# Scaled one-hots, expert weights' casts and normalised rows of a two-layer attention and mixture-of-experts kernel put elsewhere

## The chip, the cores and the metric

One core of one Trainium2 chip runs the whole program. The metric is the device time of one execution in microseconds (us), the median of several runs.

## The reference

Two layers, each attention over a context and then a mixture of experts, on x of 32 x 128 tokens by 256, all in fp32. Each block is added to x.

```python
x = x + _L0_xattn_ref(_layernorm(x), ctx, ctx, mask, ...)
x = x + _L0_ffn_ref(_layernorm(x), router_w, router_b, w1, w3, w2)   # 4 experts, F = 1024
x = x + _L1_xattn_ref(_layernorm(x), ctx, ctx, ...)
x = x + _L1_ffn_ref(_layernorm(x), ..., gate_w, Wg, Wu, Wd, sWg, sWu, sWd)  # 8 experts and a shared one, 512

# _L0_ffn_ref
probs = softmax(xf @ router_w + router_b)
top_p, top_i = top_k(probs, 2)
gates = zeros((T, e)).at[arange(T)[:, None], top_i].add(top_p / sum(top_p))
h = silu(einsum('td,edf->etf', xf, w1)) * einsum('td,edf->etf', xf, w3)
out = einsum('te,etd->td', gates, einsum('etf,efd->etd', h, w2))

# _L1_ffn_ref
out = _swiglu(xf, sWg, sWu, sWd)
for e in range(8):
    out = out + w[:, e:e + 1] * _swiglu(xf, Wg[e], Wu[e], Wd[e])
```

## The kernel before

The program is a row of stages, each a block with its own code for every engine, and a barrier between blocks: attention of layer 0, router of layer 0, routed experts of layer 0, attention of layer 1, router, shared expert, routed experts of layer 1. Inside a block each engine runs its instructions in the order in which they are written, and waits on semaphores.

**Splitting.** Matmuls of the experts run in a one-pass format, so each fp32 operand is kept as a rounded high part and a low part (high pass, low pass, and the low part of the activations against the high weights). ScalarE makes a high part by a cast, VectorE the low part by `rest`, whole minus high (line 56). Weights are split in pieces of 128x1024: 16 pieces of gate and up (`raw` to `high` and `low`) and 8 of down (`raw_down` to `high_down` and `low_down`) in layer 0. `late_pieces` groups them by expert, 6 pieces for each of 4. `low` is written over `raw`, `high_down` over X.

**Router of layer 0.** VectorE computes softmax, top 2 and the slot of each token: slots are sorted by expert and cut in 67 tiles of 128 rows. Then the table is turned round (which token and which gate belongs to each slot) by 64 fp32 matmuls (L1171), one for each of 32 token tiles and both choices: `hot_row` is a one-hot of the row in the tile, `hot_tile` one-hots of the tile scaled by two fields of `meta`, the gate and the token's number (L1294, L1296). Both have 4 buffers: VectorE waits with step k for TensorE's step k - 4 (`hot_used`). ScalarE meanwhile casts the 16 pieces of gate and up (L1185), writes 32 tiles of normalised rows that SP's queue stores to `rows` (L1191, L1151), and casts the 8 down pieces (L1196). VectorE ends with the table's columns (`m_gate`, `m_place`) and the low parts of expert 0's 6 pieces. Then the block ends.

**Routed experts of layer 0.** Per tile: GpSimd gathers 128 rows by index, TensorE transposes them (L1421), ScalarE and VectorE split them, and for two halves u of F: gate product (L1439), silu on ScalarE (L1514), up product, product with silu on VectorE (`hid`, L1577), transpose of `hid` (L1465), its split (`hT_high` L1524, `hT_low`), down product; then scaling and a scatter-add. A half's transpose and down product come one half late. Tiles 0 to 3 are written out, the others run in a loop. After tiles 0 to 3 VectorE makes the low parts of the other 18 pieces, 5, 5, 4 and 4.

**Shared expert of layer 1.** 32 tiles of tokens, with one half each. `normalise(j)` on VectorE (L1331, L1333) writes the normalised rows of tile j twice, with gate and number behind, into `xin` (2 buffers); TensorE transposes them and GpSimd scatters them to `slots_in` by two indirect DMAs. VectorE's turn i is: normalise(i + 1), hT_low(i - 1), xT_low(i + 1), hid(i), y(i - 1). `over_shared` puts a low part of layer 1's weights between turns: 10 of gate and up behind pairs of turns 4 to 23, 7 of down behind single turns from 24 on.

## Time and profile before

| | us |
|---|---|
| Median of 3 runs | 2078.3 (2077.65 to 2078.89) |
| Profiled execution | 2079.75 |
| Its span, first to last instruction | 2078.0 |
| TensorE (PE) busy | 1859.4 |
| VectorE (DVE) busy | 1185.6 |
| ScalarE (ACT) busy | 837.3 |
| GpSimd (POOL) busy | 761.3 |
| Mean granted TensorE clock | 0.952 of full |

Busy times are unions of an engine's instructions. Registers, branches, semaphores and the issue of DMAs are not counted. In the row of a timeline `x16` says how many instructions are merged in it; `[1.50 <-DVE f0r_hT_low L56]` is the engine's idle time before it and what ended that. Names like `f0r_sg` are tiles: f0r for layer 0's routed experts, f1s for layer 1's shared one, r for a router, m for what a layer keeps. The granted clock is the share of TensorE's full 2.4 GHz, 0.50 being 1.2 GHz.

### The profile page before, as it was taken

What the parts mean: (1) busy time and instruction counts of PE and PEld (TensorE: products, weight loads), DVE (VectorE), ACT (ScalarE), POOL (GpSimd) and SP (SyncE); (2) the same over time, 40 slices, a digit from 0 to 9 for tenths busy, and PEclk for the clock granted to TensorE, in tenths of its full rate; (3) what the DMA queues carried; (4) which work ended last, traced back from release to release, by engine and by line L of the source; (5) the groups of instructions that cost most, each with busy time, mean ns of one, the idle gap of its engine ahead of it and who ended that gap; (6) DMA issues with size and microseconds to landing.
All of it is one profiled execution on the core that took longest, in us unless ns stands there. A gap on an engine that the chain in (4) does not pass through costs nothing. (4 is left out here: it accounts for less than half of the span.)

```text
span 2078.0 us, 49417 instructions
## 1 busy us (share of the span) xinstructions
PE 1859.4 (89%) x14556; PEld 1575.9 (76%) x14557; DVE 1185.6 (57%) x2863; ACT 837.3 (40%) x1757; POOL 761.3 (37%) x1292
## 2 busy tenths in 40 slices
PE   5999996769999999999976899999559979999997
PEld 4888884658888888888864677777447768888886
DVE  4788785965333333333335788887566655444443
ACT  2667665612222222222213666666432234222222
POOL 4877874013333333232321232332233323333333
PEclk9999998579999999999997999999779999999999
DMA  6511110201111111111114612111112223333332
GB/s 211 192 45 38 38 46 27 81 18 29 26 30 25 30 25 28 27 28 28 25 28 155 222 61 63 53 61 54 47 41 74 75 61 50 55 50 56 52 54 38
DMA packets 116454, 122.09 MB, mean 59 GB/s; under 512 B 21568, under 2 KB 105536, under 8 KB 116384
## 3 DMA queue, kind: packets, MB, share of 16 engines
q1 hardware_dynamic: 90224, 85.85, 13.2%
q0 software_dynamic: 26160, 35.34, 10.4%
q8 instruction: 40, 0.66, 0.1%
q14 instruction: 30, 0.25, 0.0%
HBM read 64.12 MB, written 48.63 MB: 54 GB/s over the span
## 5 line engine op out<-in xcount | busy, mean ns | idle before, releaser
L56 DVE TENSOR_TENSOR f0r_hT_low<-bank,f0r_hT_high 128x512 fp32r<-128x512 f32 x134 | 92.7, 692 | 324.6 <-ACT f0r_hT_high L1524 324.6
L1514 ACT ACTIVATE f0r_sg<-bank 128x512 f32<-128x512 f32 x134 | 80.2, 599 | 479.0 <-PE bank L1439 479.0
L732 ACT COPY a_weightsT<-bank 128x512 f32<-128x512 f32 x256 | 148.2, 592 | 108.8 <-PE bank L898 105.8
L1439 PE MATMUL bank<-high,f0r_xT_high 128*128 x536 | 180.7, 418 | 9.2 <-issue 8.6
L1439 PE MATMUL bank<-low,f0r_xT_high 128*128 x536 | 167.7, 394 | 0.0
L1439 PE MATMUL bank<-high,f0r_xT_low 128*128 x536 | 166.9, 392 | 0.0
L727 ACT ACTIVATE a_scores<-a_scores 128x512 f32<-128x512 f32 x256 | 161.0, 641 | 10.0 <-POOL a_scores L393 9.8
L898 PE MATMUL bank<-ident,a_scores 128*128 128x128 f32 x1024 | 155.4, 280 | 0.7 <-ACT a_kT L716 0.4
L393 POOL TENSOR_TENSOR a_scores<-a_scores,a_mx 128x512 f32<-128x512 f32 x128 | 131.9, 1041 | 46.4 <-DVE a_mx L514 46.2
L1514 ACT ACTIVATE f1r_sg<-bank 128x512 f32<-128x512 f32 x71 | 42.4, 598 | 247.7 <-PE bank L1439 247.7
L898 PEld LDWEIGHTS bank<-ident,a_scores 128*128 128x128 f32 x1024 | 116.4, 144 | 24.0 <-issue 20.6
L1687 POOL TENSOR_TENSOR f0r_turn_taken<-eps 128x1 f32<-128x1 f32 x67 | 12.9, 193 | 321.8 <-DVE f0r_index L1599 321.5
L910 PE MATMUL bank<-a_weightsT,a_vsb 128*32 128x128 f32 x2048 | 102.8, 283 | 25.0 <-ACT a_weightsT L732 12.9
L1688 POOL DMA_INDIRECT out<-f1r_y,f1r_index x71 | 112.9, 1590 | 33.4 <-issue 17.3
L56 DVE TENSOR_TENSOR f1r_hT_low<-bank,f1r_hT_high 128x512 fp32r<-128x512 f32 x71 | 49.1, 692 | 129.0 <-ACT f1r_hT_high L1524 129.0
L1688 POOL DMA_INDIRECT sums<-f0r_y,f0r_index x67 | 106.5, 1589 | 35.8 <-issue 35.5
L1439 PEld LDWEIGHTS bank<-low,f0r_xT_high 128*128 128x128 f32 x536 | 101.2, 189 | 22.9
L1439 PEld LDWEIGHTS bank<-high,f0r_xT_low 128*128 128x128 f32 x536 | 100.8, 188 | 23.3
L1322 POOL DMA_INDIRECT slots_in<-f1s_xin,m_slot x64 | 61.7, 965 | 124.4 <-DVE f1s_xin L1333 114.3
L1439 PE MATMUL bank<-high,f1r_xT_high 128*128 x284 | 96.7, 421 | 7.4 <-issue 6.8
L1577 DVE TENSOR_TENSOR f0r_hid<-bank,f0r_sg 128x512 f32<-128x512 f32 x134 | 92.0, 687 | 7.7 <-PE bank L1439 1.6
L406 POOL TENSOR_TENSOR a_nvar<-a_nmv,eps 128x1 f32<-128x1 f32 x64 | 12.2, 191 | 228.9 <-DVE a_nmv L554 228.9
(276 smaller groups left out, 4762.2 us busy)
## 6 DMA issues: line engine op xcount, KB each, us to landing
f1r_xin<-slots_in SPq DMA_DIRECT2D x71, 128.0 KB, 2.0
slots_in<-a_zeros SPq DMA_DIRECT2D x32, 258.0 KB, 2.7
a_ctxT<-ctx SPq DMA_DIRECT2D x64, 128.0 KB, 2.1
raw<-L_ffn_w SPq DMA_DIRECT2D x2, 4096.0 KB, 15.5
X<-a_xw SPq DMA_DIRECT2D x64, 128.0 KB, 2.0
sums<-a_xw SPq DMA_DIRECT2D x32, 128.0 KB, 1.8
raw_down<-L_ffn_w SPq DMA_DIRECT2D x1, 4096.0 KB, 18.2
rows<-r_rows SPq DMA_DIRECT2D x32, 128.0 KB, 1.7
```

Of the source, the lines that this page charges most:

```text
L56: return dve.tensor_tensor(out, whole, high.bitcast(F32), ALU.subtract)
L393: pool.tensor_tensor(s, s, m, ALU.subtract).then_inc(shifted, 1)
L727: act.activation(SM[:, p, j, :], SM[:, p, j, :], ACT.Exp, scale=1.0 if first else D ** -0.5).then_inc(probs, 1)
L732: act.copy(PTs[:, j % 2, :], PT[j % 2][:]).then_inc(pt_copied, 1)
L898: last = pe.transpose(PT[j % 2][:, x * P:(x + 1) * P], SM[:, p, j, x * P:(x + 1) * P], ident[:])
L910: last = pe.matmul(O[x * VROW:(x + 1) * VROW, j * P:(j + 1) * P], vsb[:, p, h, :], PTs[:, j % 2, x * P:(x + 1) * P], start=True, stop=True)
L1322: pool.indirect_dma_start(out=st["xs"], out_offset=bass.IndirectOffsetOnAxis(ap=st["slot"][:, which, t:t + 1], axis=0), in_=rows[:, slot, ...
L1439: last = pe.matmul(out, lhs(a, c), w(b, c), start=start and number == 0 and c == 0, stop=stop and number == 2 and c == chunks - 1)
L1514: act.activation(sg[:, r, :], Gb[r][:], ACT.Silu).then_inc(silu_done, 1)
L1577: dve.tensor_tensor(hid[:], Ub[r][:], sg[:, r, :], ALU.mult).then_inc(hid_ready, 1)
L1687: pool.tensor_tensor(turn_taken[:, p:p + 1], core.eps[:], core.eps[:], ALU.add).then_inc(turns, 1)
L1688: pool.indirect_dma_start(out=core.sums[moe.layer], out_offset=bass.IndirectOffsetOnAxis(ap=index[:, p:p + 1], axis=0), in_=y[:, p, :], in ...
```

## The change

Four things are moved. In layer 0's router VectorE writes a one-hot of the tile once (`hot_one`), and ScalarE scales it into the two fields of `hot_tile`; TensorE waits for `hot_scaled`. ScalarE's casts of weights leave their place ahead of the rows: the 6 pieces of expert 0 are cast behind the one-hots, the other 18 after tiles 0 to 3 of the routed stage, where VectorE's low parts stand already. VectorE's low part waits for the high part of its own piece. In the shared stage tile i + 2 is normalised at the end of turn i, where tile i + 1 was at the turn's start.

```diff
@@ -99,7 +99,8 @@
         if layer == 0:
             of = lambda e: [(False, 2 * e), (False, 2 * e + 1), (False, 8 + 2 * e), (False, 8 + 2 * e + 1),
                             (True, 2 * e), (True, 2 * e + 1)]
-            return [[(*piece, piece == of(e)[-1]) for piece in of(e)] for e in range(4)]
+            parts = [(*piece, piece == of(e)[-1]) for e in range(4) for piece in of(e)]
+            return [parts[a:b] for a, b in ((0, 6), (6, 11), (11, 16), (16, 20), (20, 24))]
         return [[(False, 5, False), (False, 13, True)], [(False, 6, False), (False, 14, True)],
                 [(False, 7, False), (False, 15, False), (True, 7, True)]]
 
...
@@ -1167,7 +1169,7 @@
             pe.matmul(TOTb[:, 0:nt * E], ones[:], flat, start=True, stop=True).then_inc(prefix, 1)
             if not second:
                 for k in range(2 * nt):
-                    pe.wait_ge(hot_ready, k + 1)
+                    pe.wait_ge(hot_scaled, k + 1)
                     pe.matmul(found[:, 0:2 * moe.tiles], hot_row[:, k % 4, :], hot_tile[:, k % 4].rearrange("p f s -> p (f s)"),
                               start=k == 0, stop=k == 2 * nt - 1).then_inc(hot_used, 1)
 
@@ -1180,7 +1182,7 @@
                 for which in range(3):
                     act.copy(core.shared(0, which), core.shared(None, which)).then_inc(shared_high, 1)
             act.wait_ge(core.experts_loaded, 48 * (moe.layer + 1))
-            for k in (0, 1, 2, 3, 4, 8, 9, 10, 11, 12) if second else range(16):
+            for k in (0, 1, 2, 3, 4, 8, 9, 10, 11, 12) if second else ():
                 high, low, raw = core.pieces(False)(k)
                 act.copy(high, raw).then_inc(core.high_ready[moe.layer], 1)
             if not second:
@@ -1191,9 +1193,16 @@
                     act.activation(rows[:, t % 4, :], core.X[:, t, :], ACT.Identity, bias=shift_by[:, 1, t:t + 1],
                                    scale=st["norm"][:, t, 2:3]).then_inc(rows_ready, 1)
                 act.wait_ge(rows_ready, nt)
-                for k in range(8):
-                    high, low, raw = core.pieces(True)(k)
-                    act.copy(high, raw).then_inc(core.down_high, 1)
+                for k in range(2 * nt):
+                    t, which = divmod(k, 2)
+                    act.wait_ge(hot_ready, k + 1)
+                    for field in range(2):
+                        last = act.activation(hot_tile[:, k % 4, field, :], hot_one[:, k % 4, :], ACT.Copy,
+                                              scale=st["meta"][:, t, which, field:field + 1])
+                    last.then_inc(hot_scaled, 1)
+                for down, k, last_of_expert in core.late_pieces(0)[0]:
+                    high, low, raw = core.pieces(down)(k)
+                    act.copy(high, raw).then_inc(core.high_ready[0], 1)
 
         @block.vector
         def _(dve):
@@ -1292,10 +1301,8 @@
                 if k >= 4:
                     dve.wait_ge(hot_used, k - 3)
                 dve.tensor_scalar(hot_row[:, k % 4, :], row_no[:], of_slot[:, 0, which, t:t + 1], None, ALU.is_equal)
-                for field in range(2):
-                    last = dve.tensor_scalar(hot_tile[:, k % 4, field, :], tile_no[:, 0:n], of_slot[:, 1, which, t:t + 1],
-                                             st["meta"][:, t, which, field:field + 1], ALU.is_equal, ALU.mult)
-                last.then_inc(hot_ready, 1)
+                dve.tensor_scalar(hot_one[:, k % 4, :], tile_no[:, 0:n], of_slot[:, 1, which, t:t + 1], None,
+                                  ALU.is_equal).then_inc(hot_ready, 1)
             dve.wait_ge(hot_used, 2 * nt)
             link(dve.tensor_copy(st["gate"][:], found[:, 0:n]))
             link(dve.tensor_copy(found_id[:], found[:, n:2 * n]))
@@ -1304,10 +1311,9 @@
             link(tt(found_id[:], found_id[:], cmp_tile[:, 0:n, 0], ALU.add))
             link(dve.tensor_scalar(found_id[:], found_id[:], -1.0, None, ALU.add))
             link(dve.tensor_copy(st["place"][:], found_id[:]))
-            dve.wait_ge(core.high_ready[0], 16)
-            dve.wait_ge(core.down_high, 8)
-            for down, k, last_of_expert in core.late_pieces(0)[0]:
+            for at, (down, k, last_of_expert) in enumerate(core.late_pieces(0)[0]):
                 high, low, raw = core.pieces(down)(k)
+                dve.wait_ge(core.high_ready[0], at + 1)
                 made_low = rest(dve, low, raw, high)
             made_low.then_inc(core.low_done[0], 8)
 
@@ -1366,7 +1372,7 @@
         Gb, Ub, HTb = core.bank[0:2], core.bank[2:4], core.bank[4:6]
         Yb, XTb = core.bank[6], core.bank[7]
 
-        late = core.late_pieces(moe.layer)
+        late = core.late_pieces(moe.layer)[1 - moe.layer:]
         if routed:
             late_high = sem("late_high")
             turns, gathering, x_in, meta_loaded = sem("turns"), sem("gathering"), [sem("x_in0"), sem("x_in1")], sem("meta_loaded")
@@ -1544,7 +1550,7 @@
 
             def body_and_highs(i, p):
                 body(i, p)
-                if moe.layer == 1 and isinstance(i, int) and i < len(late):
+                if isinstance(i, int) and 0 <= i < len(late):
                     for down, k, last_of_expert in late[i]:
                         high, low, raw = core.pieces(down)(k)
                         act.copy(high, raw).then_inc(late_high, 1)
@@ -1605,14 +1611,13 @@
 
             if not routed:
                 normalise(0, 0)
+                normalise(1, 1)
             if gathers:
                 next_index(0, 0)
                 next_index(1, 1)
             xt(0, 0)
 
             def body(i, p):
-                if not routed and within(i, 0, n - 1):
-                    normalise(i + 1, 1 - p)
                 if gathers and within(i, 0, n - 2):
                     next_index(i + 2, p)
                 for u in range(U):
@@ -1629,6 +1634,8 @@
                         if routed and not gathers and isinstance(i, int) and i == 1:
                             places()
                         result(i - 1, 1 - p)
+                if not routed and within(i, 0, n - 2):
+                    normalise(i + 2, p)
 
             def low(down, k, sem, count):
 
@@ -1643,18 +1650,11 @@
 
             def body_and_lows(i, p):
                 body(i, p)
-                if not isinstance(i, int) or not 0 <= i < 4:
+                if not isinstance(i, int) or not 0 <= i < len(late):
                     return
-                if moe.layer == 1:
-                    lows = late[i] if i < len(late) else []
-                    made = sum(len(pieces) for pieces in late[:i])
-                else:
-                    lows = [piece for pieces in late[1:] for piece in pieces][(0, 5, 10, 14)[i]:(5, 10, 14, 18)[i]]
-                for at, (down, k, last_of_expert) in enumerate(lows):
-                    if moe.layer == 1:
-                        made_low = low(down, k, late_high, made + at + 1)
-                    else:
-                        made_low = low(down, k, core.down_high, 8)
+                made = sum(len(pieces) for pieces in late[:i])
+                for at, (down, k, last_of_expert) in enumerate(late[i]):
+                    made_low = low(down, k, late_high, made + at + 1)
                     if last_of_expert:
                         made_low.then_inc(core.low_done[moe.layer], 8)
 
...
```

The order of ScalarE's instructions, from the exponential of layer 0's router to tile 0 of its routed experts, before:

```order
L1177 ACTIVATE r_big<-m_logits 128x128
L1185 CAST high<-raw 128x1024 x16
L1191 ACTIVATE r_rows<-X,r_shift_by,m_norm 128x256 x32
L1196 CAST high_down<-raw_down 128x1024 x8
L1080 UNCONDITIONAL_BRANCH
L1508 UNCONDITIONAL_BRANCH
L1519 CAST f0r_xT_high<-bank 128x256
L1514 ACT_TABLE_LOAD
L1514 ACTIVATE f0r_sg<-bank 128x512
L1519 CAST f0r_xT_high<-bank 128x256
L1514 ACTIVATE f0r_sg<-bank 128x512
L1524 CAST f0r_hT_high<-bank 128x512
```

And after, up to the rows that open the routed stage:

```order
L1179 ACTIVATE r_big<-m_logits 128x128
L1193 ACTIVATE r_rows<-X,r_shift_by,m_norm 128x256 x32
L1200 ACTIVATE r_hot_tile<-r_hot_one,m_meta 128x67 x128
L1205 CAST high<-raw 128x1024 x4
L1205 CAST high_down<-raw_down 128x1024 x2
L1081 UNCONDITIONAL_BRANCH
```

The 16 casts ahead of the rows are gone, 128 scaled copies stand behind them, and 6 casts end the block. Further on, ScalarE after the change, tile 0's last silu to tile 1's first:

```order
L1520 ACTIVATE f0r_sg<-bank 128x512
L1530 CAST f0r_hT_high<-bank 128x512
L1556 CAST high<-raw 128x1024 x4
L1556 CAST high_down<-raw_down 128x1024
L1520 ACTIVATE f0r_sg<-bank 128x512
```

Five casts now stand between tile 0's last `hT_high` and tile 1's first silu.

VectorE in the loop of the shared stage, from a turn's y over the low part to the next turn's hT_low, before:

```order
L1595 TENSOR_TENSOR f1s_y<-bank,X 128x256
L56 ISA
L56 TENSOR_TENSOR low<-raw,high 128x1024
L1711 REGISTER_ALU
L1711 COMPARE_AND_BRANCH
L1711 UNCONDITIONAL_BRANCH
L1711 ISA
L36 REGISTER_ALU
L1331 ISA x2
L1331 TENSOR_SCALAR f1s_xin<-X,m_norm 128x256 x2
L1333 ISA
L1333 TENSOR_SCALAR f1s_xin<-m_meta 128x2x2
```

And after:

```order
L1601 TENSOR_TENSOR f1s_y<-bank,X 128x256
L1337 ISA x2
L1337 TENSOR_SCALAR f1s_xin<-X,m_norm 128x256 x2
L1339 ISA
L1339 TENSOR_SCALAR f1s_xin<-m_meta 128x2x2
L56 ISA
L56 TENSOR_TENSOR low<-raw,high 128x1024
L1711 REGISTER_ALU
L1711 COMPARE_AND_BRANCH
L1711 UNCONDITIONAL_BRANCH
L1711 ISA
L56 TENSOR_TENSOR f1s_hT_low<-bank,f1s_hT_high 128x512
```

The normalise of the next-but-one tile now stands ahead of the low part instead of behind it; y and hT_low keep their places.

## Rows read from the trace of the kernel before

**Rows 1.** the page, busy time, share of the span and instructions of each engine
```profile
PE 1859.4 (89%) x14556; PEld 1575.9 (76%) x14557; DVE 1185.6 (57%) x2863; ACT 837.3 (40%) x1757; POOL 761.3 (37%) x1292
```

**Rows 2.** busy us (x instructions) by engine, clock, DMA, in three stretches
```profile
357.00:418.00 61.00, 42.56 (x132) 32.98 (x132) 57.15 (x257) 39.74 (x57) 0.35 (x2) 0.50 0.20 69
450.00:480.00 30.00, 28.17 (x172) 24.43 (x171) 23.92 (x36) 7.28 (x15) 8.41 (x11) 1.00 0.16 27
1530.00:1706.00 176.00, 161.85 (x960) 137.80 (x960) 112.42 (x238) 52.88 (x104) 61.74 (x64) 0.99 0.20 71
```

**Rows 3.** timeline, start of layer 0's router: start, us, engine, line, operands [idle]
```profile
358.50 15.22 ACT L1185 CAST high<-raw 128x1024 fp32r<-128x1024 f32 x16
...
373.62 2.07 ACT L1191 ACTIVATE r_rows<-X,r_shift_by,m_norm 128x256 f32<-128x256 f32 x4
...
375.83 0.28 DVE L1294 TENSOR_SCALAR r_hot_row<-r_row_no,r_of_slot 128x128 f32<-128x128 f32 x1
...
376.03 0.53 DVE L1296 TENSOR_SCALAR r_hot_tile<-r_tile_no,r_of_slot,m_meta 128x67 f32<-128x67 f32 x2
...
376.62 41.37 PE L1171 MATMUL bank<-r_hot_tile,r_hot_row 128*128 128x134 f32 x128 [11.76 <-DVE r_hot_tile L1296]
```

**Rows 4.** one line's instructions: ns min/median/max, first and last start
```profile
L1191 ACT ACTIVATE r_rows<-X,r_shift_by,m_norm x32: 583/585/602, 373.6 to 392.8; 128x256 f32<-128x256 f32 x32
...
L698 ACT ACTIVATE a_kT<-bank,a_bk x64: 359/364/372, 22.6 to 323.1; 128x128 f32<-128x128 f32 x64
...
L1177 ACT ACTIVATE r_big<-m_logits x2: 309/362/416, 358.3 to 1499.5; 128x128 f32<-128x128 f32 x1, 128x256 f32<-128x256 f32 x1
```

**Rows 5.** timeline, end of layer 0's router and start of its tiles
```profile
416.58 0.53 DVE L1296 TENSOR_SCALAR r_hot_tile<-r_tile_no,r_of_slot,m_meta 128x67 f32<-128x67 f32 x2
418.02 0.23 DVE L1300 COPY m_gate<-bank 128x67 f32<-128x67 f32 x1 [0.91 <-PE bank L1171]
...
419.57 4.63 DVE L56 TENSOR_TENSOR low<-raw,high 128x1024 fp32r<-128x1024 f32 x4
...
432.46 0.69 PE L1421 MATMUL bank<-ident,f0r_xin 128*128 128x128 f32 x2 [14.48 <-DMA f0r_xin<-rows,f0r_from_index]
```

**Rows 6.** timeline, layer 0's tiles 0 and 1
```profile
441.07 0.58 ACT L1524 CAST f0r_hT_high<-bank 128x512 fp32r<-128x512 f32 x1
...
443.07 4.62 DVE L56 TENSOR_TENSOR low<-raw,high 128x1024 fp32r<-128x1024 f32 x4
...
445.14 0.60 ACT L1514 ACTIVATE f0r_sg<-bank 128x512 f32<-128x512 f32 x1 [3.49 <-PE bank L1439]
...
446.96 0.62 PE L1439 MATMUL bank<-high_down,f0r_hT_high 128*128 x4
...
449.54 0.74 PE L1439 MATMUL bank<-high_down,f0r_hT_low 128*128 x4 [1.50 <-DVE f0r_hT_low L56]
```

**Rows 7.** waits from 1490 to 1720: total us, times, longest
```profile
PE bank L1421 <- DVE f1s_xin L1333: 27.5, 17, 15.5
```

**Rows 8.** timeline, two turns of the shared stage
```profile
1565.97 1.09 PE L1439 MATMUL bank<-high,f1s_xT_high 128*128 128x512 f32 x4
...
1570.88 1.09 PE L1439 MATMUL bank<-high,f1s_xT_high 128*128 128x512 f32 x4
...
1571.62 1.22 DVE L56 TENSOR_TENSOR low<-raw,high  x1
...
1573.62 0.44 PE L1421 MATMUL bank<-ident,f1s_xin 128*128 128x128 f32 x2 [0.75 <-DVE f1s_xin L1333]
1573.65 0.69 DVE L56 TENSOR_TENSOR f1s_hT_low<-bank,f1s_hT_high 128x512 fp32r<-128x512 f32 x1
...
1576.23 0.64 PE L1439 MATMUL bank<-high,f1s_hT_low 128*128 128x256 f32 x4
...
1576.71 1.09 PE L1439 MATMUL bank<-high,f1s_xT_high 128*128 128x512 f32 x4
```

**Rows 9.** rows of f1s_xin, the scatter's time from issue to landing
```profile
DMA to landing us min/median/max: 2.4/2.6/3.0
```

More of the change, by code:

```diff
@@ L1101, in router @@
             found, found_id = core.bank[4], sb("found_id", [P, moe.tiles])
+            hot_one, hot_scaled = sb("hot_one", [P, 4, moe.tiles]), sem("hot_scaled")
             hot_ready, hot_used, shift_ready = (sem(s) for s in ("hot_ready", "hot_used", "shift_ready"))
@@ L1767, in build @@
         core.experts_loaded = core.sem("experts_loaded")
-        core.low_done, core.down_high = [core.sem("low_done0"), core.sem("low_done1")], core.sem("down_high")
+        core.low_done = [core.sem("low_done0"), core.sem("low_done1")]
         core.high_ready = [core.sem("high_ready0"), core.sem("high_ready1")]
```

## The prediction

> **What bounds the kernel now.** I read the page first: TensorE is busy 89% of the span and no other engine over 57% [rows 1]. So an edit to VectorE or ScalarE pays only where TensorE waits for them. The table by stretches shows where that is. In layer 0's router (357 to 418 us) TensorE has little to do, at half its clock (0.50), VectorE is busy 57.15 us of 61 and ScalarE's work is on nobody's way [rows 2]. In layer 1's shared stage (1530 to 1706 us) TensorE is busy 161.85 us of 176 [rows 2]. The list of waits names one cause there: the transpose of the next tile (L1421) waits for its normalised rows (f1s_xin) 17 times, 27.5 us in all; the first wait, 15.5 us, is the router's own, which leaves 12.0 us for 16 waits, 0.75 us each [rows 7]. These two places are the two that the change touches on the path. The rest of the span is untouched and moves up with what comes before it.
>
> **Part 1, the one-hots.** Before, each of 64 steps takes VectorE three instructions; the loop runs from 375.83 to 416.58 + 0.53 = 417.11 us, 41.3 us / 64 = 0.645 us a step [rows 3, 5]. No wait is shown for VectorE there, TensorE follows it. After, VectorE writes hot_row and one unscaled hot_one; the two scaled copies are ScalarE's.
>
> When ScalarE can start: its order was 16 casts (15.22 us), then 32 rows. The rows run from 373.62 to 392.8 + 0.585 = 393.4 us, 19.8 us [rows 3, 4], paced by their buffers' 32 stores on SP's queue; the casts leave from ahead of them, so they start at about 358.5 us and end at 358.5 + 19.8 = 378.3 us. I leave their pace as it was. VectorE starts its one-hots at 375.8 us as before and fills the four buffers.
>
> What a step costs ScalarE: its 128x67 activation with one scale per partition is not in this trace. Nearest rows: 128x128 with one operand per partition, 364 ns; 128x128 and 128x256 without, 309 and 416 ns, so 0.84 ns a column; 128x256 with two, 585 ns [rows 4]. That gives 364 - 61 x 0.84 = 313 ns for 67 columns from the first, and 309 - 51 + 100 = 358 ns from the second (two such operands add 585 - 416 = 169 ns, so one adds under 100). Four 585 ns instructions take 2.07 us [rows 3], that is (2.07 - 0.585) / 3 = 0.495 us from start to start, so neighbours overlap by 0.09 us. One costs 0.22 to 0.27 us, a step 0.44 to 0.54 us; I take 0.485.
>
> The four buffers make a loop as well: VectorE's 0.20 us to hot_one's start (376.03 - 375.83) and at most 0.28 us for hot_one [rows 3], ScalarE's 0.24 + 0.335 us, TensorE's 418.02 - 417.11 = 0.91 us from the operand to its result in VectorE's hands [rows 5], and two hand-overs of 0.05 us (TensorE starts at 376.62, the operand ends at 376.56) [rows 3]: 2.0 us for four steps, 0.50 us a step. What TensorE alone needs for a step isn't shown; it kept pace with 0.645 us. I take **0.49 us a step**, with 0.44 and 0.645 as ends.
>
> Sum: 378.3 + 64 x 0.49 = 409.7 us for the last scaled one-hot, against 417.1: **7.4 us earlier**. Ends: 0.44 gives 10.6 us, 0.645 gives 417.11 - (378.3 + 41.3) = -2.5 us, a loss. What comes after is unchanged in length if ScalarE's six casts for expert 0 keep ahead of VectorE's six lows. ScalarE starts them at 409.7, at 0.95 us each [rows 3]; VectorE's lows start 419.57 - 417.11 = 2.5 us after the last one-hot and take 1.16 us each (4.63 / 4) [rows 5]. Two highs are ready by then and the gap widens: nothing. So the lows end 7.4 us earlier, and with them the barrier, the gather and the first transpose at 432.46 us [rows 5].
>
> What the Trainium skill says against this: "ScalarE: Activation LUTs", rules for kernel authors, puts multiplies on VectorE, since it is up to about 3 times faster per element in bf16. Taken to the letter, three times VectorE's 0.22 us is 0.66 us a copy, 1.32 us a step, and the 7.4 us would become a loss of 378.3 + 84.5 - 417.1 = 45.7 us. These operands are fp32, and the trace shows 128x128 at 309 ns on ScalarE against 0.28 us on VectorE [rows 3, 4], so the rule does not bite here; the same page's costs (186 ns, 0.833 ns a column, 93 ns for each per-partition operand, 93 ns of overlap) agree with the 585 and 0.495 us shown, and give 0.484 us a step.
>
> **Part 2, the late highs.** 18 of the 24 casts now run on ScalarE after tiles 0 to 3, in groups of 5, 5, 4, 4, at 0.95 us: 17.1 us, new in a stage where TensorE is the bound. VectorE's lows of the same pieces stand where they stood. After tile 0 ScalarE is free at 441.07 + 0.58 = 441.65 us, VectorE starts the lows at 443.07 [rows 6], 1.4 us later and slower (1.155 against 0.95), so no low waits. ScalarE ends its group at 441.65 + 4.8 = 446.5 us. Queued behind it is the next silu, 445.14 before: 1.3 us late. Behind that stands the hT_high cast which the down product needs; TensorE comes to that product at about 446.7 us (its merged row reads 446.96) and would be held 0.7 to 0.8 us. But that product's last pass waits for VectorE anyway, until 449.54 us, 1.50 us idle [rows 6]: the cover is VectorE's own group of lows. **Cost 0**; without that cover 0.8 us, four times, 3.2 us. A gain is excluded, as nothing leaves VectorE or TensorE here.
>
> **Part 3, shared rows two tiles ahead.** The order shows that this moves less than its name: normalise(j) stood first in turn j - 1 and now stands last in turn j - 2, next to it. What it passes is the low cast that 17 turns have between them (10 of gate and up, 7 of down); 16 of these are followed by a normalise, and 16 is the number of the waits. A turn without one takes 1570.88 - 1565.97 = 4.91 us, a turn with one 1576.71 - 1570.88 = 5.83 us [rows 8]; the low stands at 1571.62 and TensorE waits 0.75 us for the transpose's rows behind it. After, the rows are ready one low, about 1.15 us, earlier. VectorE's next step, hT_low, starts when it did, for the sum ahead of it is the same. Is something else late next? hT_low ends at 1573.65 + 0.69 = 1574.34, and TensorE comes to the pass that reads it at 1576.23, after the change near 1575.3: in time [rows 8]. VectorE's 112.42 us hold 32 tiles and 17 lows of 1.16 us: 2.9 us a tile, 4.1 us with a low, under 4.91 [rows 2, 5]. POOL's scatters must have landed before a buffer is reused: 3.0 us at most [rows 9], against two turns of 4.9 us less about 3 us for the issue, so some 4 us are to spare. Saving: 16 x (5.83 - 4.91) = **14.7 us**; the waits alone give 12.0.
>
> **The sum.** 7.4 + 0 + 14.7 = 22.1 us. The profiled execution took 2079.75 us (span 2078.0, 1.75 around it) and comes to 2057.7; the runs' median is 2078.3, 1.4 lower. I forecast 2078.3 - 22.1 = **2056.2 us**.
>
> **Rivals.**
> (a) Both gains, as above: 2054 to 2060 us. 62%.
> (b) The one-hots gain nothing: ScalarE's two activations do not overlap, or the hand-overs stretch the four-buffer loop, to 0.645 us a step or some more. For it: three engines in a loop of four buffers, at half clock. Against: back-to-back activations overlap [rows 3]. Router +2.5 us instead of -7.4: 2066.1 us. 12%.
> (c) The normalise moves but the turn stays long, because hT_low, xT_low and hid stand behind the same sum of work and TensorE waits for one of these in the transpose's place. For it: every VectorE step after the low stands as late as before. Against: hT_low has 0.9 us to spare by the reckoning above. If half of the 14.7 us stays: 2063.5; if all of it, 2070.9 us. 13%.
> (d) The late highs hold TensorE for their whole lateness, 1.3 us and more in each of four tiles, beside a gain in the rest: 2056.2 + 5 = 2061 us. 6%.
> (e) Slower. The late highs hold the silu so long that TensorE idles in tiles 0 to 3 and its granted clock falls to 1.2 GHz, the level of the router (0.50) [rows 2]. A tile has 58 TensorE instructions, and 172 take 28.17 us at full clock [rows 2], so 9.5 us a tile; four tiles at half clock cost 38 us more: 2094 us. It turns into a loss when over 22 us, some two and a third tiles, run at half clock. Against: the 1.50 us of idle time after tile 0 is at an equal place now, and the shared stage keeps 0.99 with 16 waits [rows 2, 6]. "TensorE: Matmul & The Clock Gate" (the Trainium skill), part 1, says that the clock falls after an idle stretch; this row shows none for idle 1.50 us. 3%.
> (f) Neither part pays: the one-hots as in (b) and the whole of (c), 2078.3 + 2.5 = 2080.8 us; or only one of them gives a little, 2075 us. 4%. That the change doesn't do what it says is excluded by the order, which shows the 128 ScalarE instructions and the moved normalise.
>
> **How the numbers follow.** The likeliest is (a). The range takes in (a), (b) and (d) and half of (c): from 2053 us (0.44 us a step gives 3.2 us more) to 2067 us. A measurement of this kernel can tell about 0.2%, 4.2 us, from no change: faster means below 2074.1 us, which (a) to (d) all are, 93%. Within 0.2%: (f), 4%. Slower: (e), 3%.
>
> **What would show it.** In the profile after: ScalarE's rows (L1193) begin near 358.5 us; 128 instructions of 128x67 at 310 to 360 ns, 0.49 us a step; m_gate near 410.6 us instead of 418.02; TensorE's first transpose of layer 0's tiles near 425.1 us instead of 432.46; after tile 0 one wait of about 1.5 us for hT_low and none for silu; in the shared stage no wait of L1421 for f1s_xin but the first, and turns of 4.9 us throughout. A step of 0.6 us or more, a long wait for f0r_sg or f0r_hT_high in tiles 1 to 4, or turns of 5.3 us and more would prove the parts wrong one by one.

## The result and the profile after

The changed kernel takes **2052.95 us** (median of 4 runs, 2051.30 to 2055.39) against 2078.6 us in the same comparison: ratio 0.9879, 95% interval 0.9866 to 0.9891. That is 25.6 us less, where 22.1 were forecast. The median lies at the very edge of the range (2053 to 2067 us) and under the 2054 to 2060 us of case (a), so the forecast was short. Its profiled execution took 2053.29 us, 2051.6 of it span.

Where it went shows best stage by stage. A stage here runs from the first instruction named to the next one: the router's first (L1214 before, L1223 after), the first transpose of layer 0's routed stage, the last matmul there, the first normalised rows of the shared stage, the last down product there, the end. All in us, from each run's timeline.

| | attention 0 | router 0 | routed 0 | attention and router 1 | shared | rest |
|---|---|---|---|---|---|---|
| before | 357.0 | 75.5 | 648.2 | 448.4 | 176.0 | 372.9 |
| after | 355.7 | 66.5 | 647.3 | 449.4 | 161.2 | 371.4 |
| difference | -1.2 | **-9.0** | -0.9 | +0.9 | **-14.8** | -1.5 |

Two stages carry 23.8 of the 26.4 us between these two executions. The attention stages, whose code is the same, differ by 1.2 and 0.9 us; over all thirteen executions of this document they lie anywhere from 353.6 to 357.0 and from 444.5 to 452.3. That is the spread of single executions, and the reason to compare stages and not only whole times.

The table by stretches of the kernel after, as [rows 2]: busy us (x instructions) of PE, PEld, DVE, ACT, POOL, then the clock and DMA.

```profile
357.00:418.00 61.00, 32.27 (x132) 22.27 (x132) 51.49 (x202) 53.68 (x167) 0.00 (x0) 0.72 0.20 69
1520.00:1680.00 160.00, 158.77 (x960) 138.85 (x960) 109.12 (x237) 51.32 (x104) 72.59 (x64) 0.98 0.22 78
```

TensorE's granted clock in the router was 0.50 throughout [rows 2]; now it averages 0.72. In the shared stage TensorE is busy 158.77 us of 160, where 161.85 of 176 stood before. ScalarE's two groups there, answering to [rows 4]:

```profile
L1193 ACT ACTIVATE r_rows<-X,r_shift_by,m_norm x32: 583/587/601, 357.3 to 375.4; 128x256 f32<-128x256 f32 x32
```

```profile
L1200 ACT ACTIVATE r_hot_tile<-r_hot_one,m_meta x128: 334/347/367, 376.0 to 406.8; 128x67 f32<-128x67 f32 x128
```

The rows begin at 357.3, as soon as ScalarE has its exponential, 16.3 us earlier than before (15.1 when counted from the router's start). The scaled copies take 347 ns in the median. From the first, 375.99, to the end of the last, 407.16, the 64 steps take 31.2 us: 0.487 us a step. The timeline of the router's end, answering to [rows 5]:

```profile
407.04 3.90 ACT L1205 CAST high<-raw 128x1024 fp32r<-128x1024 f32 x4
...
407.75 0.23 DVE L1307 COPY m_gate<-bank 128x67 f32<-128x67 f32 x1 [1.48 <-PE bank L1173]
...
409.31 4.63 DVE L56 TENSOR_TENSOR low<-raw,high 128x1024 fp32r<-128x1024 f32 x4
...
422.29 0.69 PE L1427 MATMUL bank<-ident,f0r_xin 128*128 128x128 f32 x2 [14.57 <-DMA f0r_xin<-rows,f0r_from_index]
```

m_gate starts at 407.75 instead of 418.02, the first transpose at 422.29 instead of 432.46. Tile 0 and 1, answering to [rows 6]:

```profile
430.88 3.90 ACT L1556 CAST high<-raw 128x1024 fp32r<-128x1024 f32 x4
...
435.62 0.61 ACT L1520 ACTIVATE f0r_sg<-bank 128x512 f32<-128x512 f32 x1
...
436.82 0.77 PE L1445 MATMUL bank<-high_down,f0r_hT_high 128*128 x4 [0.29 <-ACT f0r_hT_high L1530]
...
438.89 0.74 PE L1445 MATMUL bank<-high_down,f0r_hT_low 128*128 x4 [0.82 <-DVE f0r_hT_low L56]
```

The five casts (four and one) stand behind tile 0. The silu behind them comes 1.1 us later after its tile's hT_high cast than before (4.6 instead of 3.5 us), and little of that reaches TensorE: what it now waits for is the hT_high cast, 0.29 us, and then hT_low, 0.82 us: 1.11 us for the one wait of 1.50 before. And the shared stage, first the list of waits, as [rows 7], then a turn with a low part, as [rows 8]:

```profile
PE bank L1427 <- DVE f1s_xin L1339: 15.5, 1, 15.5
```

```profile
1550.77 1.09 PE L1445 MATMUL bank<-high,f1s_xT_high 128*128 128x512 f32 x4
...
1552.25 1.22 DVE L56 TENSOR_TENSOR low<-raw,high  x1
...
1552.61 0.38 PE L1427 MATMUL bank<-ident,f1s_xin 128*128 128x128 f32 x2
...
1555.64 1.09 PE L1445 MATMUL bank<-high,f1s_xT_high 128*128 128x512 f32 x4
```

Only the router's own wait of 15.5 us is left. The turn takes 1555.64 - 1550.77 = 4.87 us, low part included (5.83 before), and the transpose at 1552.61 has no idle time ahead of it.

The 14.8 us of this stage are a sum of two things. The rows of `f1s_y`, before and after, give the 31 turns from tile 0's result to tile 31's:

```profile
L1595 DVE TENSOR_TENSOR f1s_y<-bank,X x32: 423/425/425, 1540.6 to 1705.2; 128x256 f32<-128x256 f32 x32
```

```profile
L1601 DVE TENSOR_TENSOR f1s_y<-bank,X x32: 424/425/425, 1531.5 to 1680.2; 128x256 f32<-128x256 f32 x32
```

The turns take 164.6 us before and 148.7 us after, 15.9 us less. The start of the stage, from the first normalised rows to tile 0's result, takes 11.5 and 12.5 us, 1.1 us more. The change isn't the cause of that: the start takes 11.4 to 11.7 us in six of the thirteen executions, where the granted clock rises 4.7 to 5.3 us after the first rows, and 12.5 to 12.9 us in the other seven, where it rises after 7.1 to 7.8 us, and both kinds occur with and without the move.

### The profile page after: what moved, and what is told of

It reads as the page before. It is cut to its first block and busy times, and to the rows that moved or that the text cites. A ratio compares the mean times of both kernels' runs of the same rounds, so it can differ in the third digit from the quotient of the medians.

```text
span 2051.6 us, 49498 instructions
## 1 busy us (share of the span) xinstructions
PE 1845.8 (90%) x14556; PEld 1565.5 (76%) x14557; DVE 1170.5 (57%) x2799; ACT 866.3 (42%) x1885; POOL 769.7 (38%) x1292
## 5 line engine op out<-in xcount | busy, mean ns | idle before, releaser
L1687 POOL TENSOR_TENSOR f0r_turn_taken<-eps 128x1 f32<-128x1 f32 x67 | 12.9, 192 | 321.4 <-DVE f0r_index L1605 321.1
L1445 PEld LDWEIGHTS bank<-high,f0r_xT_low 128*128 128x128 f32 x536 | 100.8, 188 | 23.2
L1328 POOL DMA_INDIRECT slots_in<-f1s_xin,m_slot x64 | 72.6, 1134 | 99.3 <-DVE f1s_xin L1339 89.2
```

The lines of the kernel that those rows point to most:

```text
L1328: pool.indirect_dma_start(out=st["xs"], out_offset=bass.IndirectOffsetOnAxis(ap=st["slot"][:, which, t:t + 1], axis=0), in_=rows[:, slot, ...
L1445: last = pe.matmul(out, lhs(a, c), w(b, c), start=start and number == 0 and c == 0, stop=stop and number == 2 and c == chunks - 1)
```

## The experiments

The forecast's sum comes out 3.5 us short, and the question is whether its reasons hold. Theory: (1) the router gains because a step costs ScalarE 0.485 us and ScalarE is free for it since its casts have gone; (2) the late casts are free because VectorE's low parts cover them; (3) the shared stage gains 16 times because the rows no longer stand behind a low part. The rivals are the prediction's (b) to (e), and that the gain comes from the casts moved, not from the shorter step. Each run's stages, cut as above:

| | attention 0 | router 0 | routed 0 | attention and router 1 | shared | rest |
|---|---|---|---|---|---|---|
| normalise alone | 355.5 | 75.5 | 647.6 | 451.9 | 161.8 | 371.5 |
| all but the normalise | 356.2 | 66.5 | 647.6 | 448.6 | 176.7 | 372.1 |
| all but the one-hots | 354.5 | 75.5 | 647.1 | 444.5 | 160.6 | 371.0 |
| one-hots alone | 355.0 | 87.1 | 648.9 | 448.9 | 175.8 | 372.8 |
| six buffers | 355.6 | 66.3 | 648.4 | 450.1 | 160.1 | 370.5 |
| two buffers | 355.0 | 98.3 | 648.4 | 450.4 | 161.3 | 371.2 |
| 18 casts in one group | 356.2 | 66.5 | 661.4 | 447.8 | 160.4 | 371.0 |
| more VectorE work | 354.5 | 66.5 | 648.1 | 448.0 | 163.5 | 370.7 |
| mixed loop | 355.4 | 65.8 | 647.4 | 449.0 | 161.6 | 371.4 |
| low parts behind the gathers | 353.6 | 61.0 | 647.8 | 452.3 | 161.2 | 371.4 |
| both | 355.1 | 60.2 | 648.7 | 449.5 | 161.7 | 371.2 |

**The normalise alone**, on the kernel before:

```diff
             if not routed:
                 normalise(0, 0)
+                normalise(1, 1)
...
             def body(i, p):
-                if not routed and within(i, 0, n - 1):
-                    normalise(i + 1, 1 - p)
...
                         result(i - 1, 1 - p)
+                if not routed and within(i, 0, n - 2):
+                    normalise(i + 2, p)
```

> The kernel before with the shared rows normalised two tiles ahead and nothing else. Theory (16 low parts no longer stand ahead of the next tile's rows): turns with a low part fall from 5.83 to 4.87 us, 16 times, 15 us less: 2063.6 us against 2078.6, ratio 0.993. Rival (the gain needs the earlier stages, or the chain of VectorE's work keeps the turn): 0 to 7 us less, 2071 us or more.

Measured: 2061.59 us (2059.05 to 2065.46), before 2079.83, ratio 0.9910 (0.9895 to 0.9925). The shared stage falls from 176.0 to 161.8 us, its 31 turns from 164.6 to 149.1, the router's stays at 75.5. The list of waits of its shared stage:

```profile
PE bank L1421 <- DVE f1s_xin L1333: 15.5, 1, 15.5
```

**All but the normalise**: the same edit taken back from the changed kernel.

> The changed kernel with the normalise put back to the start of the next turn. Theory (the router's part alone): about 10 us less than before, 2068.5 us, ratio 0.995; all 16 waits of about 0.75 us for the normalised rows are back. If the parts are additive, this saving and that of the normalise alone sum to the whole 25.6 us. Rival (parts share a resource, such as the clock's state in later stages): the sum misses by over 3 us.

Measured: 2067.96 us (2064.17 to 2070.46), ratio 0.9941 (0.9928 to 0.9955). Router 66.5, shared 176.7 us, and its list of waits has the sixteen back (27.4 - 15.5 = 11.9 us):

```profile
PE bank L1427 <- DVE f1s_xin L1339: 27.4, 17, 15.5
```

By stage the two parts add up: 14.2 us in the shared stage of the one, 9.0 us in the router of the other, 23.2 us against 23.8 in the changed kernel. The whole times sum to 18.2 + 11.9 = 30.1 us, 4.5 us over. By the mark set beforehand (over 3 us) the rival of a shared resource would hold. But the mark was too narrow: the three intervals are 3.1, 2.8 and 2.6 us to either side, which makes 4.9 us for the sum's miss, and the table shows that the excess is not in the changed stages. So it can't be told from nothing.

**All but the one-hots**: VectorE writes both scaled copies, the rest is the changed kernel.

```diff
-                    pe.wait_ge(hot_scaled, k + 1)
+                    pe.wait_ge(hot_ready, k + 1)
...
-                for k in range(2 * nt):
-                    t, which = divmod(k, 2)
-                    act.wait_ge(hot_ready, k + 1)
-                    for field in range(2):
-                        last = act.activation(hot_tile[:, k % 4, field, :], hot_one[:, k % 4, :], ACT.Copy, ...)
-                    last.then_inc(hot_scaled, 1)
...
-                dve.tensor_scalar(hot_one[:, k % 4, :], ..., ALU.is_equal).then_inc(hot_ready, 1)
+                for field in range(2):
+                    last = dve.tensor_scalar(hot_tile[:, k % 4, field, :], ..., ALU.is_equal, ALU.mult)
+                last.then_inc(hot_ready, 1)
```

> The changed kernel with VectorE writing both scaled one-hots again, 0.645 us a step; the casts stay late, the normalise stays two tiles ahead. Theory (the gain of the router comes from the shorter step; late casts cost and bring nothing): 2063.6 us, as with the normalise alone; granted clock in the one-hot loop 0.50. Rival A (late casts cost TensorE time in tiles 0 to 3): 3 us or more above that. Rival B (taking casts out of ScalarE's way is the gain): close to the changed kernel's 2053 us.

Measured: 2060.22 us (2054.85 to 2063.32), ratio 0.9913 (0.9899 to 0.9926), the same as the normalise alone. The router is back at 75.5 us though its casts are late: rival B falls. Layer 0's routed stage takes 647.1 us with the late casts and 647.6 us without (the run above): rival A falls. The loop's stretch in the table (clock: the 0.50 ahead of the DMA's numbers):

```profile
374.00:413.00 39.00, 38.87 (x121) 30.28 (x122) 39.00 (x183) 6.50 (x8) 0.00 (x0) 0.50 0.04 14
```

**The one-hots alone**, on the kernel before: the edit above the other way round. The expectation puts the eight down casts ahead of the scaling; in the kernel that ran they stand behind it, so its 15 us do not apply. What the order that ran leads to is read here from the run's own rows, after the fact: scaling from 390.3 us, when the rows are done, to 421.5; down casts to 429.0; low parts, which wait for all of them, to 436.0 against 426.5: 9.5 us late, and 11.4 us when counted from the router's start, which comes 1.9 us sooner here.

> The kernel before with the one-hots scaled by ScalarE, but its 16 casts ahead of the rows and its 8 down casts ahead of the scaling, as they were. Theory (ScalarE is free for the scaling only after its rows and casts, at 401.1 us, and a step takes it 0.485 us): last scaled one-hot at 432.2 instead of 417.1 us, 15 us slower: 2093.6 us. Rival (the step is what counts, and the casts could have stayed): 8 to 10 us faster than before, 2069 us. A second question: does the granted clock rise in the loop again, when it starts 25 us later at the same pace? The pace theory says yes.

Measured: 2087.88 us (2086.56 to 2090.27), ratio 1.0038 (1.0023 to 1.0054): slower than before, with the shorter step in it. The router takes 87.1 us, 11.6 more. VectorE's timeline has the wait:

```profile
422.05 0.23 DVE L1306 COPY m_gate<-bank 128x67 f32<-128x67 f32 x1 [1.48 <-PE bank L1172]
...
429.15 4.63 DVE L56 TENSOR_TENSOR low<-raw,high 128x1024 fp32r<-128x1024 f32 x4 [5.58 <-ACT high_down L1204]
```

Of the 11.6 us, 6.0 are the later m_gate (67.0 us after the router's start, 61.1 before), since the scaling waits for the 16 casts and the rows. The other 5.6 us are VectorE's wait for the eight down casts, which this edit has put behind the loop. So neither half of the router's edit is of use by itself: the shorter step without the casts moved costs 11.6 us, the casts moved without the shorter step bring 0.0, both bring 9.0. A kernel with the down casts ahead of the scaling, as the expectation has it, was not run. The expectation's second question, the clock, by stretches:

```profile
390.00:395.00 5.00, 4.00 (x17) 3.92 (x17) 2.91 (x13) 4.97 (x20) 0.00 (x0) 0.51 0.24 82
395.00:400.00 5.00, 5.00 (x23) 3.14 (x22) 4.74 (x23) 5.00 (x22) 0.00 (x0) 1.00 0.00 0
400.00:422.00 22.00, 22.00 (x92) 13.47 (x91) 19.27 (x86) 22.00 (x90) 0.00 (x0) 1.00 0.00 1
```

The scaling starts at 390.3 us at the quicker pace, and the clock is 1.00 from about 395 us, where at VectorE's pace it was 0.50 through the whole loop.

**Six and two buffers** for `hot_row`, `hot_one` and `hot_tile` in the changed kernel (for two):

```diff
-            hot_row, hot_tile = sb("hot_row", [P, 4, P]), sb("hot_tile", [P, 4, 2, moe.tiles])
+            hot_row, hot_tile = sb("hot_row", [P, 2, P]), sb("hot_tile", [P, 2, 2, moe.tiles])
...
-                if k >= 4:
-                    dve.wait_ge(hot_used, k - 3)
+                if k >= 2:
+                    dve.wait_ge(hot_used, k - 1)
```

> The changed kernel with six buffers for the one-hots instead of four. Theory (ScalarE's two activations set the step): the step stays at 0.485 us, the router's stage at 66.5 us. Rival (the loop through four buffers sets it, 2.0 us / 4): the step falls to below 0.47 us, 1 us or more less.

> The changed kernel with two buffers for the one-hots. This measures the loop through three engines: reckoned at 2.0 us at half clock, so 1.0 us a step, 64 x (1.0 - 0.485) = 33 us more: 2086 us. If the granted clock rises at this slower pace too, the loop is some 0.3 us shorter, 0.85 us a step, 23 us more. From the clock before (0.50 at 0.645 us a step) I expect it to stay at 0.50.

Measured with six: 2052.53 us (2050.21 to 2054.84), before 2077.20, ratio 0.9884 (0.9867 to 0.9900); router 66.3 us. Nothing moves that a time could show: ScalarE sets the step, not the loop, except at the loop's start. There the clock is still 0.50, and of the changed kernel's first steps of TensorE two, four steps apart, take 0.54 and 0.53 us instead of 0.48; with six buffers they take 0.49 and 0.48. With two: 2085.86 us (2082.19 to 2086.35), ratio 1.0038 (1.0023 to 1.0052); router 98.3 us, 31.8 more. VectorE starts two steps every 1.99 us:

```profile
390.68 0.29 DVE L1303 TENSOR_SCALAR r_hot_row<-r_row_no,r_of_slot 128x128 f32<-128x128 f32 x1 [1.05 <-PE bank L1173]
...
392.67 0.28 DVE L1303 TENSOR_SCALAR r_hot_row<-r_row_no,r_of_slot 128x128 f32<-128x128 f32 x1 [1.05 <-PE bank L1173]
```

which is the loop of three engines, reckoned at 2.0 us from the rows of before. The stretch of the loop, and its clock:

```profile
380.00:440.00 60.00, 38.80 (x120) 29.44 (x120) 27.28 (x121) 33.63 (x121) 0.00 (x0) 0.50 0.00 1
```

So with four buffers the loop needs about 0.50 us a step at half clock, a hair more than ScalarE's 0.487.

**All 18 late casts behind tile 0**, in the changed kernel:

```diff
-                    for down, k, last_of_expert in late[i]:
+                    groups = late[i:i + 1] if moe.layer == 1 else (late if i == 0 else [])
+                    for down, k, last_of_expert in [piece for group in groups for piece in group]:
```

> The changed kernel with all 18 late casts in one row behind tile 0, 17.1 us on ScalarE, instead of 5, 5, 4 and 4; VectorE's low parts stay in four groups. Theory (a group costs nothing only as long as VectorE's low parts cover it): ScalarE comes to tile 1's silu 12 us late, TensorE idles about 11 us: 2064 us. Rival (e) of the prediction adds: TensorE's granted clock falls to 0.50 after that idle time, and some 5 us of the next tiles' work take twice as long, 2069 us. Rival: nothing happens, as ScalarE is idle 70% of that stage: 2053 us.

Measured: 2064.28 us (2063.41 to 2067.41), ratio 0.9943 (0.9927 to 0.9960); layer 0's routed stage 661.4 us, 14.0 more. Its timeline and the table by stretches:

```profile
448.55 0.59 ACT L1520 ACTIVATE f0r_sg<-bank 128x512 f32<-128x512 f32 x1
...
449.74 1.19 PE L1445 MATMUL bank<-high_down,f0r_hT_high 128*128 x4 [12.63 <-ACT f0r_hT_high L1530]
450.73 1.05 PE L1445 MATMUL bank<-low_down,f0r_hT_high 128*128 x4
```

```profile
441.00:455.00 14.00, 5.26 (x18) 4.60 (x19) 2.16 (x5) 8.89 (x12) 1.55 (x2) 0.52 0.03 11
```

ScalarE comes to tile 1's silu at 448.55 us, TensorE has idled 12.63 us for hT_high, and its clock is down in 441 to 455 us. The theory's 11 us of idle time and the rival's clock are both there. Against the changed kernel's 1.1 us of waits at this place TensorE waits 11.5 us more; the other 2.5 us fit the matmuls from 449.7 to about 455 us, which run at half clock. The 13 casts that VectorE's first group of low parts doesn't cover take 12.4 us of ScalarE. A late cast is thus free only as long as something covers it. What the five casts would cost if VectorE's five low parts were not beside them (the prediction's 0.8 us a tile) was not run.

**More VectorE work** in the shared stage:

```diff
+        pad = None if routed else sb("pad", [P, 8, P])
...
                 dve.wait_ge(sem, count)
+                if not routed:
+                    again = ident[:].unsqueeze(1).broadcast_to([P, 8, P])
+                    dve.tensor_tensor(pad[:], again, again, ALU.add)
                 return rest(dve, low, raw, high)
```

> The changed kernel with one more VectorE instruction of 128x1024 (a sum of the identity with itself, unused) ahead of each of the 17 low parts in the shared stage. By the sum of the prediction VectorE's work in such a turn is 4.1 us of 4.87, so 0.8 us are to spare: with 1.16 us more the turn should be about 5.25 us, 16 x 0.4 = 6 us more, 2059 us. Rival (the order of the steps binds sooner than their sum, because hT_low and xT_low stand behind): the full 1.16 us, 18 us more. Rival (far more to spare): 0.

Measured: 2053.76 us (2052.99 to 2055.04), ratio 0.9892 (0.9876 to 0.9909); shared stage 163.5 us, 2.3 more. Here too the stage's start hides a part, as it takes 11.6 us and not 12.5:

```profile
L1602 DVE TENSOR_TENSOR f1s_y<-bank,X x32: 414/424/425, 1528.6 to 1680.6; 128x256 f32<-128x256 f32 x32
```

The 31 turns take 152.0 us, 3.3 us more than the 148.7 of the changed kernel, where 6 were expected. VectorE in three turns near the end:

```profile
1642.80 0.42 DVE L1602 TENSOR_TENSOR f1s_y<-bank,X 128x256 f32<-128x256 f32 x1
...
1643.89 1.22 DVE L1647 TENSOR_TENSOR f1s_pad<-ident 128x1024 f32<-128x1024 f32 x1
1645.03 1.22 DVE L56 TENSOR_TENSOR low_down<-raw_down,high_down  x1
...
1647.88 0.42 DVE L1602 TENSOR_TENSOR f1s_y<-bank,X 128x256 f32<-128x256 f32 x1
...
1652.97 0.42 DVE L1602 TENSOR_TENSOR f1s_y<-bank,X 128x256 f32<-128x256 f32 x1
```

A turn with a low part is 1647.88 - 1642.80 = 5.08 us, and VectorE is idle 0.14 us or less in it, where the changed kernel's is idle about 0.9 us. TensorE's turns with a low part are 5.05 to 5.13 us (4.87 in the changed kernel), those without stay within 0.01 us of 4.87. So 17 times 1.14 us of work more costs 17 times about 0.2 us: some 0.9 us were to spare in a turn, not the 0.8 of the sum, as its work is about 3.9 us and not 4.1. Rival (c), a chain of VectorE steps that binds, would need some 0.9 us more work in a turn than the changed kernel has.

**A better version.** With a step of 0.487 us ScalarE bounds the loop, and VectorE's 0.42 us leave it idle. And from the table to the first gate product VectorE makes 6.9 us of low parts, then waits out the block's end and the gather. Two edits on the changed kernel. Mixed loop:

```diff
+                if k % 8 == 7:
+                    for field in range(2):
+                        last = dve.tensor_scalar(hot_tile[:, k % 4, field, :], ..., ALU.is_equal, ALU.mult)
+                    last.then_inc(hot_own, 1)
+                    continue
```

(ScalarE skips these steps, TensorE waits for `hot_own` there.) Low parts behind the gathers:

```diff
-                for down, k, last_of_expert in core.late_pieces(0)[0]:
+                for down, k, last_of_expert in core.late_pieces(0)[0][0:2]:      # ScalarE, router
...
+            if gathers:                                                          # ScalarE, routed stage
+                for down, k, last_of_expert in core.late_pieces(0)[0][2:]:
+                    high, low, raw = core.pieces(down)(k)
+                    act.copy(high, raw).then_inc(core.high_ready[0], 1)
             xt(0, 0)
...
                 next_index(0, 0)                                                 # VectorE, routed stage
                 next_index(1, 1)
+                for at, (down, k, last_of_expert) in enumerate(core.late_pieces(0)[0]):
+                    high, low, raw = core.pieces(down)(k)
+                    dve.wait_ge(core.high_ready[0], at + 1)
+                    made_low = rest(dve, low, raw, high)
+                made_low.then_inc(core.low_done[0], 8)
```

> The changed kernel, but in every eighth step of the one-hot loop VectorE writes both scaled copies itself and ScalarE skips the step. If ScalarE sets the step (0.485 us), eight steps now take it 7 x 0.485 = 3.4 us and VectorE 7 x 0.42 + 0.645 = 3.6 us, 0.45 us a step, 2.2 us less in the router: 64.3 instead of 66.5 us. If TensorE or a hand-over sets it, nothing changes.

> The changed kernel with expert 0's six low parts, and four of its six casts, moved out of the router's block to the start of the routed one, behind the indices of the first two gathers. On the way from the table to the first gate product stand 6.9 us of low parts, then 1.85 us for the block's end, then 4.2 us of gather, with VectorE idle in both; now low parts and gather overlap. First gate product about 5 us earlier: 2048 us. Rival (the block's end waits for ScalarE, or the casts hold the first rows' split): 2 us or less.

> Both: the mixed loop and the low parts behind the first gathers. If the two are additive, 7 us less than the changed kernel: 2046 us.

Measured: mixed 2052.23 us (2048.89 to 2052.95), before 2077.93, ratio 0.9871 (0.9855 to 0.9886); router 65.8 us, 0.7 less and not 2.2. From 375.60 to 405.85 us its loop takes 0.473 us a step, not 0.45. The list of waits has ScalarE waiting for VectorE's one-hot 7 times, 2.2 us in all: after a step that VectorE does alone ScalarE runs dry. And the last step is VectorE's own, with 0.82 us from its end to m_gate where the changed kernel has 0.59. In whole times the mixed loop can't be told from the changed kernel (ratio 0.9879). Low parts behind the gathers: **2045.21 us** (2043.25 to 2048.92), ratio 0.9839 (0.9825 to 0.9852). Its timeline at the start of the routed stage:

```profile
409.32 4.62 DVE L56 TENSOR_TENSOR low<-raw,high 128x1024 fp32r<-128x1024 f32 x4
409.50 1.09 POOL L1681 TENSOR_TENSOR f0r_turn_taken<-eps 128x1 f32<-128x1 f32 x1 [55.38 <-DVE f0r_from_index L1609]
410.77 2.01 POOL L1682 DMA_INDIRECT f0r_xin<-rows,f0r_from_index  x1 [0.18 <-issue]
...
414.59 0.69 PE L1422 MATMUL bank<-ident,f0r_xin 128*128 128x128 f32 x2 [9.02 <-DMA f0r_xin<-rows,f0r_from_index]
...
416.36 1.22 PE L1440 MATMUL bank<-high,f0r_xT_high 128*128 x2 [1.08 <-DVE low_down L56]
```

From the router's first instruction to the first gate product it takes 416.36 - 353.64 = 62.7 us, the changed kernel 423.69 - 355.74 = 68.0 us, so 5.2 us less, as expected. The whole time is 7.7 us under the changed kernel's, with intervals that don't touch; the 2.5 us beyond the 5.2 are within the spread of single executions. Both together: 2046.11 us (2043.43 to 2049.87), ratio 0.9846 (0.9833 to 0.9860), router 60.2 us; in whole times it can't be told from the second alone.

## Why the prediction was right

**What bounds.** The two stages that the list of waits and the table by stretches pointed to carry the gain, -9.0 and -14.8 us. That held. What was off are sizes, and they are named below.

**ScalarE's start.** Forecast 378.3 us; with the router starting 1.2 us sooner in this execution that is 377.1, measured 376.0. The rows took 18.7 us and not 19.8, as ScalarE waits 7 times for a store, 2.0 us, and not 8 times, 3.0 us. A term over by 1.1 us.

**The step.** Forecast 0.49, measured 0.487 us; a copy 347 ns, between the 313 and 358 reckoned from two rows. The loop at half clock was reckoned at 2.0 us and measured at 1.99. Rival (b), 0.645 us a step or more, falls with the step itself.

**TensorE's end of the loop.** The 0.91 us from the last operand to m_gate were carried over; they are 407.75 - 407.16 = 0.59 us. What I hadn't foreseen is that the clock would rise: with a matmul step every 0.645 us it had stayed at 0.50, with one every 0.487 us it rose to 1.00 at 382.7 us, within the loop. That saves 0.3 us at the end. It was also some luck for the 0.49: at half clock the four buffers bind at about 0.50 us a step, up to 0.8 us more over the 64 steps than was measured. With the 1.1 us of the rows and the 0.3 us of the end, the router's 7.4 become 8.8 us, and the step of 0.487 instead of 0.49 makes it the 9.0 that were measured.

**The rule on multiplies.** Its 45.7 us of loss did not come: a scaled copy in fp32 takes ScalarE 347 ns where VectorE's took 306. VectorE is the faster one here too, as the rule of the Trainium skill ("ScalarE: Activation LUTs", rules for kernel authors) has it, but by 1.1 times and not by the up to 3 times that it gives for bf16. The move pays all the same, as VectorE was what the loop waited for. That page's costs, 0.484 us a step by the estimate in the prediction, agree with the 0.487 measured.

**The late casts at nothing.** Held, and by the cover named: 647.6 without and 647.1 us with them, 14.0 us more when 18 casts stand where five are covered. The 0.7 us at tile 1's down product came as 0.29 us. Rivals (d) and (e) fall for the change itself; (e)'s mechanism is real, it showed when the casts stood in one group.

**The normalise.** Forecast 14.7, measured 14.8 us, 14.2 when done alone. That these agree to 0.1 us is luck: the turns gained 15.9 us, and the stage's start happened to be 1.1 us longer in the execution after. Over all runs the 31 turns take 164.2 to 164.6 us in the three without the move and 148.7 to 149.1 in the nine with it and without added work, 15.1 to 15.9 us less. The mechanism is the forecast one, and the sum was short by about 1 us: the turns are now 4.87 and not 4.91 us, 16 x (5.83 - 4.87) = 15.4. The 12.0 us of the waits alone were too low; what the other 0.2 us of such a turn are, no run separates.

**Short by 3.5 us.** Between the two profiled executions it is 26.4 - 22.1 = 4.3 us. Of these 1.6 are in the router (the rows, the clock at the loop's end, the step) and 0.1 in the shared stage, as above. Another 1.2 us, in the attention stages and layer 0's routed experts, are within their spread. The last 1.5 us lie behind the shared stage: it is 370.5 to 371.5 us there in the runs with the normalise moved, 372.1 to 372.9 in the three without. About 1 us of it is at the very end, behind the last matmul (11.1 before, 10.2 us after), where the last scatter-adds run out: the last one is issued 4.0 us behind the last matmul before, 3.1 us after. Why the normalise should shorten it I have not tried; it stays open.

## What to carry to other kernels

A loop over three engines is bound by the slowest one's issue time, or by the whole loop's latency over the number of buffers; work out both from rows before moving an instruction, and look at what stands ahead of the helper in its queue, since the shorter step was a loss until the casts were out of its way. Work that is off the path may be put beside an engine's busy stage as long as something already late covers it there, and in no larger groups. A preparatory step wants to stand ahead of background work of the same engine, at each place where both are free to go.

## What the runs showed of the hardware

The granted clock of the router's loop went with its pace. In the three kernels with one step of fp32 matmuls (128x134) every 0.645 us, and in the one with a step about every 1.0 us, it stayed at 1.2 GHz for the whole loop. In the nine with a step every 0.47 to 0.49 us it rose to 2.4 GHz within the loop, also in the one that began 14 us later. The busy share of the profile doesn't tell which it will be: at 0.645 us a step PE is busy 38.87 us of 39.00 and the clock is 0.50.

GpSimd was slower beside VectorE's large fp32 subtractions, which read two tiles. In the version with low parts behind the gathers its tiny addition takes 1.09 us at 409.50 and 1.17 us at 412.82, where it takes 0.19 us otherwise, and both times it ends 0.05 us after a subtraction of VectorE does (at 410.53 and 413.94 us). The two gathers' issues beside them take 2.01 and 1.78 us, 1.25 and 0.97 us in the changed kernel, where VectorE was idle then. The second pair shows that it isn't ScalarE's casts, which had ended at 413.05 us. The normalise moved has the same side effect in the shared stage: 16 of the 64 scatters are now issued beside a low part, and these issues take 1.65 us each, the other 48 take 0.96, as did all 64 before; with the added sums beside them 17 take 2.7 us. None of this cost time: in the first case the gate product waits for VectorE's low parts and not for the gather, in the second no wait for a scatter shows. But a gather that is to be hidden behind such work comes later than its own row says.
